# A graph network's edge loops: 391 groups instead of 392, the last seven written out

### Which function is being tuned?

```python
# first layer
hr  = einsum('ni,rio->rno', x, weight)                 # 3 relations
h   = segment_sum(hr[edge_type, src] * edge_weight[:, None], dst, 12500)
x   = layernorm(x + relu(h))
# second layer
m   = silu(concat([x[src], x[dst], edge_attr]) @ W1 + b1) @ W2 + b2
agg = segment_sum(m, dst, 12500) / clip(count, 1)[:, None]
gi  = concat([x, agg])
g, t = sigmoid(gi @ Wg + bg), tanh(gi @ Wt + bt)
x   = layernorm(x + layernorm(g * x + (1 - g) * t) * gamma + beta)
```

### Which lines change?

`GROUPS` becomes 391, the least that covers the edges. The loops run over 48 bodies, and the remaining seven groups are written out behind them on each engine, with the same steps. The last group has five tiles that hold edges, and GpSimd issues only those five gathers; the waits for it count five. TensorE and VectorE still work on eight tiles of that group: the last three hold what an earlier group left in the ring's buffer. Loads of edge data for groups that don't exist any more are left out. The cut diff (the steps of SyncE and ScalarE are turned into functions in the same way):

```diff
-GROUPS = -(-EDGES // (GE * STEPS)) * STEPS
+GROUPS = -(-EDGES // GE)
 BODIES = GROUPS // STEPS
-HALVES = GROUPS // HALF
+REST = GROUPS % STEPS
+LAST_TILES = -(-EDGES // P) - (GROUPS - 1) * GROUP
+HALVES = -(-GROUPS // HALF)
...
+def in_bodies(eng, step):
+    with eng.Fori(0, BODIES) as i:
+        for s in range(STEPS):
+            step(i, s, STEPS * i + s)
+    for s in range(REST):
+        step(BODIES, s, STEPS * BODIES + s)
+
+def is_last(i, s):
+    return i is BODIES and s == REST - 1
+
+def tiles_of(i, s):
+    return LAST_TILES if is_last(i, s) else GROUP
+
+def landed(i, s):
+    return 16 * (GROUP * (STEPS // RING * i + s // RING) + tiles_of(i, s))
...
-            def gather(s):
-                for u in range(GROUP):
+            def gather(s, tiles):
+                for u in range(tiles):
...
-            with pool.Fori(0, BODIES) as i:
-                for s in range(STEPS):
-                    g = STEPS * i + s
-                    if s % HALF == 0:
-                        pool.wait_ge(idx_ready, 2 * i + s // HALF + 1)
-
-                    wait_apart(pool, step_done, g + 3, passed)
-                    gather(s)
+            def step(i, s, g):
+                if s % HALF == 0:
+                    pool.wait_ge(idx_ready, 2 * i + s // HALF + 1)
+
+                wait_apart(pool, step_done, g + 3, passed)
+                gather(s, tiles_of(i, s))
+
+            in_bodies(pool, step)
...
-                    if s == 0:
+                if s == 0 and i is not BODIES:
...
-                        back(g - 1, s - 1)
-                    if s % HALF == 2:
-                        m = s // HALF
+                    back(g - 1, (s - 1) % STEPS)
+                m = s // HALF
+                if s % HALF == 2 and not (i is BODIES and m == 1):
...
-            back(GROUPS - 1, STEPS - 1)
+            in_bodies(dve, step)
+            back(GROUPS - 1, REST - 1)
...
-                    pe.wait_ge(gathered[s % RING], 16 * GROUP * (STEPS // RING * i + s // RING + 1))
+                pe.wait_ge(gathered[s % RING], landed(i, s))
...
-                    dve.wait_ge(gathered[s % RING], 16 * GROUP * (STEPS // RING * i + s // RING + 1))
+                dve.wait_ge(gathered[s % RING], landed(i, s))
```

More of the change, by code:

```diff
@@ L322, in _, with step @@
             nc.scalar.activation(keep["b2b"][:, :], fold_ps[:, 2 * D:4 * D], ACT.Copy)
-            with act.Fori(0, BODIES) as i:
-                for m in range(2):
-                    act.wait_ge(step_done, RING + 1 + STEPS * i + HALF * m + 1)
+            def step(i, s, g):
+                m = s // HALF
+                if s % HALF == 0 and not (i is BODIES and m == 1):
+                    act.wait_ge(step_done, RING + 1 + g + 1)
                     load(2 * i + m + 1, 1 - m)
+            in_bodies(act, step)
         @block.vector
@@ L372, in _, with step @@
             nc.vector.tensor_copy(b2_all[:, :], b2_sb[:, :].to_broadcast([P, P])).then_inc(b2_all_ready, 1)
[L373 to L379, removed]
-                    if s == 0:
-                        with dve.If(i > 0):
-                            back(g - 1, STEPS - 1)
-                    else:
-                        back(g - 1, s - 1)
-                    if s % HALF == 2:
-                        m = s // HALF
-                        prepare(None, 1 - m, i + 1 + m)
-                    dve.drain().then_inc(step_done, 1)
-            back(GROUPS - 1, STEPS - 1)
+            def step(i, s, g):
+                if s % HALF == 0:
+                    dve.wait_ge(dst_ready, 2 * i + s // HALF + 1)
+                lo, hi, base = block_range(nc, dve, rng, g)
+                one_hot(S[s % 2], rel[s % 2], rel_ready, g + 1, lo, s).then_inc(s_ready, 1)
+                if s == 0 and i is not BODIES:
+                    with dve.If(i > 0):
+                        back(g - 1, STEPS - 1)
+                else:
+                    back(g - 1, (s - 1) % STEPS)
+                m = s // HALF
+                if s % HALF == 2 and not (i is BODIES and m == 1):
+                    prepare(None, 1 - m, i + 1 + m)
+                dve.drain().then_inc(step_done, 1)
+            in_bodies(dve, step)
+            back(GROUPS - 1, REST - 1)
         @block.tensor
@@ L404, in aggregate, with step @@
                 return last
[L406 to L410, removed]
-                    pe.wait_ge(gathered[s % RING], 16 * GROUP * (STEPS // RING * i + s // RING + 1))
[L413 to L418, removed]
+            def step(i, s, g):
+                lo, hi, base = block_range(nc, pe, rng, g)
+                pe.wait_ge(s_ready, g + 1)
+                pe.wait_ge(gathered[s % RING], landed(i, s))
+                pe.wait_ge(acc_free, g + 1)
+                aggregate(acc, S[s % 2], s).then_inc(agg_done, 1)
+                with pe.If(lo < hi):
+                    with pe.Fori(lo + 1, hi + 1) as k:
+                        pe.wait_ge(sx_ready, base + k)
+                        aggregate(acc_x, S_x, s).then_inc(aggx_done, 1)
+            in_bodies(pe, step)
 def layer_norm_stats(nc, eng, src, stats, mv, step, n0, ready, passed):
@@ L676, in gather, with step @@
                     ).then_inc(gathered[s % RING], 16)
[L678 to L686, removed]
+            def step(i, s, g):
+                if s % HALF == 0:
+                    m = s // HALF
+                    pool.wait_ge(meta_loaded[m], 16 * (i + 1))
+                wait_apart(pool, h_added, g + 1, passed)
+                gather(s, tiles_of(i, s))
+            in_bodies(pool, step)
         @block.sync
@@ L692, in _, with step @@
                 sp.dma_start(w1e_sb[half * DE:(half + 1) * DE, half * D:(half + 1) * D], w1e).then_inc(w_loaded, 16)
[L693 to L700, removed]
+            def step(i, s, g):
+                sp.wait_ge(ea_used, g + 1)
+                sp.wait_ge(h_added, g + 1)
+                sp.dma_start(ea[s % RING][:, :], edges[ds(g), :, :].rearrange("o p e -> (o p) e")).then_inc(ea_loaded[s % RING], 16)
+                sp.dma_start(dst_all[s % RING][:, :], dst_row[ds(g), :].to_broadcast([P, GE])).then_inc(dst_loaded[s % RING], 16)
+            in_bodies(sp, step)
         @block.scalar
@@ L709, in _, with step @@
             act.wait_ge(a_ones, 2)
[L710 to L719, removed]
+            def step(i, s, g):
+                act.wait_ge(h_added, RING + g + 1)
+                nc.scalar.activation(A[s % 2][:, :, 0:D], pre[s % 2][:, :].rearrange("p (u f) -> p u f", u=GROUP),
+                                     ACT.Silu).then_inc(silu_done, 1)
+                m = s // HALF
+                if s % HALF == 1 and not (i is BODIES and m == 1):
+                    load(2 * i + m + 1, 1 - m)
+            in_bodies(act, step)
         @block.vector
@@ new lines, in _, with step @@
+            ranges = {}
+            def step(i, s, g):
+                if s == 0:
+                    ranges["now"] = block_range(nc, dve, rng, g)
+                blocks = ranges["now"]
+                lo, hi, base = blocks
+                dve.wait_ge(dst_loaded[s % RING], 16 * (STEPS // RING * i + s // RING + 1))
+                one_hot_T(ST, lo, s).then_inc(st_ready, 1)
+                with dve.If(lo < hi):
+                    with dve.Fori(lo + 1, hi + 1) as k:
+                        dve.wait_ge(hx_done, base + k - 1)
+                        one_hot_T(ST_x, k, s).then_inc(stx_ready, 1)
+                if s % HALF == 0:
+                    dve.wait_ge(dst_ready, 2 * i + s // HALF + 1)
+                one_hot(S[s % 2], rel[s % 2], rel_ready, g + 1, lo, s).then_inc(s_ready, 1)
+                if s > 0:
+                    back_prepare(ranges["before"], s - 1)
+                elif i is BODIES:
+                    back_prepare(block_range(nc, dve, rng, g - 1), STEPS - 1)
+                else:
+                    with dve.If(i > 0):
+                        back_prepare(block_range(nc, dve, rng, g - 1), STEPS - 1)
+                if s < STEPS - 1 and not is_last(i, s):
+                    following = block_range(nc, dve, rng, g + 1)
+                else:
+                    following = None
+                wait_apart(dve, h_ready, g + 1, passed)
+                with dve.If(lo < hi):
+                    wait_apart(dve, hx_done, base + hi, passed)
+                dve.wait_ge(gathered[s % RING], landed(i, s))
+                dve.wait_ge(silu_done, g + 1)
+                nc.vector.tensor_tensor(pre[s % 2][:, :], h_ps[s % 2], G[s % RING][:, :], ALU.add).then_inc(h_added, 1)
+                if s > 0:
+                    back(g - 1, ranges["before"], s - 1)
+                elif i is BODIES:
+                    back(g - 1, block_range(nc, dve, rng, g - 1), STEPS - 1)
+                else:
+                    with dve.If(i > 0):
+                        back(g - 1, block_range(nc, dve, rng, g - 1), STEPS - 1)
+                if s % HALF == 3:
+                    m = s // HALF
+                    prepare(1 - m, i + 1 + m)
```

(42 more changed lines are left out.)

### What does the profiler show before the change?

One profiled execution on the slowest core, in us unless ns is written; L12 is line 12 of the kernel. 1 busy time (PEld: TensorE's weight loads), 2 busy tenths in 40 slices (PEclk: granted clock), 3 DMA queues, 4 the chain that ended last, 5 costly groups with the idle time before them and its releaser, 6 DMA issues. The chain is left out here.

```text
span 8466.5 us, 102442 instructions
## 1 busy us (share of the span) xinstructions
PE 4880.0 (58%) x27788; PEld 4508.4 (53%) x27789; DVE 3338.8 (39%) x8472; ACT 715.3 (8%) x854; POOL 6190.5 (73%) x6354
## 2 busy tenths in 40 slices
PE   5333343444444444444567767777777777777764
PEld 3333333334444444444566666666666677767753
DVE  3223333333333333333533333334344444444459
ACT  1000000000000000000211111111111111111126
POOL 4777777777777777777377777777777777777774
PEclk7556656566666666666788888888888888898986
DMA  4222222222222222222544444444444444444432
GB/s 161 54 55 54 54 54 55 55 54 55 54 55 54 55 55 55 55 54 54 174 132 132 132 132 132 132 131 131 129 132 131 131 129 130 131 131 131 127 85 63
DMA packets 409015, 808.65 MB, mean 96 GB/s; under 512 B 158016, under 2 KB 196928, under 8 KB 406592
## 3 DMA queue, kind: packets, MB, share of 16 engines
q0 software_dynamic: 200704, 411.44, 18.9%
q1 hardware_dynamic: 133456, 336.68, 11.4%
q10 hardware_dynamic: 74352, 56.34, 2.2%
HBM read 759.02 MB, written 44.96 MB: 95 GB/s over the span
## 5 line engine op out<-in xcount | busy, mean ns | idle before, releaser
L673 POOL DMA_INDIRECT mG<-hs,mmeta_sb x3136 | 3024.6, 964 | 983.3 <-issue 951.6
L294 POOL DMA_INDIRECT G<-hr,idx x3136 | 2968.5, 947 | 1007.0 <-issue 935.0
L402 PE MATMUL ps<-G,S 128*128 128x128 f32 x6272 | 1332.3, 399 | 1943.5 <-DMA G<-hr,idx 1941.6
L402 PEld LDWEIGHTS ps<-G,S 128*128 128x128 f32 x6272 | 1255.7, 306 | 2012.4 <-issue 1466.9
L836 PE MATMUL ps<-Hd,ST 128*128 x6272 | 1097.0, 347 | 1049.5 <-DVE ST L739 1048.7
L836 PEld LDWEIGHTS ps<-Hd,ST 128*128 128x128 f32 x6272 | 1007.7, 252 | 1203.1 <-issue 1203.1
L806 DVE TENSOR_TENSOR pre<-ps,mG 128x1024 f32<-128x1024 f32 x392 | 479.9, 1224 | 2048.9 <-DMA mG<-hs,mmeta_sb 1954.1
L345 DVE TENSOR_SCALAR S<-iota_row,rel,w_sb 128x128 f32<-128x128 f32 x3136 | 854.0, 362 | 39.2 <-issue 24.8
L842 PE MATMUL ps<-A,mS 128*128 128x129 f32 x6272 | 854.2, 294 | 5.7 <-ACT A L714 5.7
L842 PEld LDWEIGHTS ps<-A,mS 128*128 128x128 f32 x6272 | 833.7, 213 | 5.9 <-ACT A L714 5.9
L830 PE MATMUL ps<-w1e_sb,ea 128*128 128x256 f32 x3136 | 743.4, 380 | 9.3 <-DMA ea<-in_edges 9.3
(11 more groups left out here) (111 smaller groups left out, 2594.6 us busy)
## 6 DMA issues: line engine op xcount, KB each, us to landing
dst_all<-in_dst_row SPq DMA_DIRECT2D x392, 512.0 KB
ea<-in_edges SPq DMA_DIRECT2D x392, 256.0 KB
G<-hr,idx POOLq DMA_INDIRECT x3136
mG<-hs,mmeta_sb POOLq DMA_INDIRECT x3136
hr<-hr_stage ACTq DMA_DIRECT2D x14, 1344.0 KB, 6.6
xT_sb<-in_xT SPq DMA_DIRECT2D x14, 448.0 KB, 4.6
x_in<-in_x SPq DMA_DIRECT2D x14, 448.0 KB, 5.2
x<-nx_sb ACTq DMA_DIRECT2D x14, 448.0 KB, 4.0
```

The costliest lines, as they stand in the source:

```text
L294: nc.gpsimd.indirect_dma_start(out=G[s % RING][:, u * P:(u + 1) * P], out_offset=None, in_=hr, in_offset=bass.IndirectOffsetOnAxis(ap=idx[ ...
L402: last = nc.tensor.matmul(out, onehot[:, u * P:(u + 1) * P], G[s % RING][:, u * P:(u + 1) * P], start=(u == 0), stop=(u == GROUP - 1))
L673: nc.gpsimd.indirect_dma_start(out=G[s % RING][:, u * P:(u + 1) * P], out_offset=None, in_=hs, in_offset=bass.IndirectOffsetOnAxis(ap=meta ...
```

### How fast was the old version?

| | before |
|---|---|
| median of 3 runs | 8467.12 us (8464.95 to 8468.14) |
| the profiled execution's own time | 8468.33 us |
| its span in the profile | 8466.5 us |
| GpSimd busy | 6190.5 us, 73% |
| TensorE busy | 4880.0 us, 58% |
| VectorE busy | 3338.8 us, 39% |
| ScalarE busy | 715.3 us, 8% |
| gathers of the first edge stage, first to last start | 102.8 to 4025.7 us |
| gathers of the second edge stage, first to last start | 4171.4 to 8150.6 us |

### What was predicted before the run?

The prediction took GpSimd's gathers to bound the kernel where the change acts. From 8467 us it took 33 us for earlier stage ends and added 5 us for loop exits: 8439 us, range 8428 to 8452 us.

### Did it help?

About level: a run takes 0.42% less time than it did.

The changed kernel takes 8431.19 us, the median of 5 runs (8426.49 to 8437.91), against 8466.09 us before, the median of 5 runs (8464.95 to 8468.14). The ratio is 0.9958, with a 95% interval of 0.9944 to 0.9973: 35 us, or 0.4%, off. The profiled execution took 8431.45 us, its span is 8429.6 us.

The account below looks back on a forecast made before the run.

Parts of the forecast that it names:

- GpSimd bounds both stages: Both edge stages: GpSimd issues 3136 gathers one after the other in each, 1.27 and 1.28 us apiece, while other engines wait.
- the first stage would end 14 us sooner: End of the first edge stage: last addition ends near 4022.9 us, where before it ended at 4037.20 us.
- the second 19 us sooner: End of the second edge stage: last addition can start near 8138.9 us instead of 8157.66 us.
- the cadence (28 us): Both edge stages: eleven fewer gathers in each would take off 13.9 + 14.1 = 28 us.
- the gathers of padding alone land late: End of the second edge stage: gathers of padding alone landed some 6 us after their issue, not 1.5.
- each loop's exit costs 2 to 3 us: Exits of both edge-stage loops: code run once on each engine costs 2 to 3 us each, 5 us in all, a guess.
- GpSimd might wait 21 us for new code at each exit: Both loop exits: 21.02 us idle paid in full gives 8476 us; held unlikely, 0.03 for a slower kernel.

### Why was the prediction right, and which of its terms was not?

The main cause of the 35 us is that GpSimd no longer gathers rows for padding at the end of the two edge stages. Eleven gathers fewer in each stage, three of group 390 and all eight of group 391, took the stages' ends from 65.4 to 40.9 us together, counted from the last gather of group 389 (the last full group), in a kernel that kept group 391 on the other engines (8436.57 us against 8466.02 us). Dropping that group on TensorE, VectorE and ScalarE as well took them to 32.1 us.

- That GpSimd bounds both stages, so that a gather less is time less: right. The gathers kept their cadence, 0.94 us and 0.30 us of idle time, up to the last one.
- That the first stage would end 14 us sooner and the second 19 us sooner, 33 us together, read from when group 390 was ready and not from the cadence (28 us): right in the sum. Measured 15.5 us and 17.8 us, 33.3 us. Two readings in it were off, in opposite directions. In the first stage TensorE's start on group 390, at 4020.35 us before, was taken as freed by the group before and not by a gather; it waited for that group's three padding gathers, which had landed at 4020.26 us. Without them TensorE went on without the 1.14 us of idle time, and the end came 1.2 us sooner than predicted. In the second stage the last addition started 3.3 us after the record of its last gather had ended, and not 1.5 us: a part of that gather landed 1.8 us behind the others, after a 16 KB packet of instructions.
- That the gathers of padding alone land late, and so weigh more than their cadence: right, and shown by a run that changed nothing but their sources. With the padding's sources spread over the table and nothing else changed, TensorE and VectorE went on 1.5 to 1.6 us after the last gather and not 6.2 to 6.5 us, the DMA engines' busy share stayed at 0.2 and not 0.9, and the ends were 9.5 us shorter (8456.38 us against 8466.02 us). The 33.3 us can thus be taken apart in this order: 9.5 us because padding read one row, 15.0 us (55.9 to 40.9) for issuing its gathers at all, 8.8 us for group 391 on the other engines. In another order the parts would be others, since that group's work was partly hidden behind its gathers, and each part is the difference of two profiled executions.
- That each loop's exit costs 2 to 3 us, 5 us in all: this is the term that failed. Measured at both exits: 0.30 us of GpSimd's idle time, as between any two gathers, so 0. With eight groups written out and nothing left out the kernel took 8461.5 us against 8466.02 us, an interval that holds no difference. Without this term the sum would have been 8434 us, against 8431 us measured. New code did have a price, at another place: the 1.8 us by which its packet held a part of the second stage's last gather, in the one execution that was profiled.
- That GpSimd might wait 21 us for new code at each exit, for 8476 us: it did not. Those 21 us stood between two stages, and 17.55 us still stand there. Before, 12.5 us of them were the wait for the stage's last addition and 8.6 us stood behind it; after, 8.8 us and 8.75 us. Nothing like them appeared at an exit.

The Trainium skill (Runtime: NRT & Kernel Launch, "Instruction fetch mechanics") says that instructions are prefetched in sequence and that a taken branch out of the window held forces a fetch and a stall. The code written out behind a loop is what follows it in the kernel; that GpSimd left both loops without a pause agrees with it, by the 0.30 us. Which engine's code was in the packet ahead of the late part the trace does not say.

### What carries over to other kernels?

Where one engine issues a stage's work item by item, read the price of the last items from the stage's end: when the item before would have been ready, and what waits for it there, not the mean cadence alone. Padding that is gathered costs twice, for the issue and, if all of it points to one row, for a late landing; leave it out, or point it to different rows where it must stay. A rest that doesn't fill the loop can be written out behind it: here GpSimd left the loops without a pause, and with nothing left out the kernel's time could not be told from before (8461.5 against 8466.02 us). The code of such a rest is fetched by DMA, and a packet of it can hold the transfer that a stage's end waits for: 1.8 us here.

### What did the runs show of the hardware?

Indirect DMAs that read one row 128 times were not expected to be slow. With padding at row 0 the DMA engines' busy share rose from 0.20 to 0.92 while they moved 39 GB/s and not 52, and the data of the last gather came 6.2 to 6.5 us after its record's end; with the sources spread it was 0.18 at 52 GB/s and 1.5 to 1.6 us. That the repeated row is the reason is shown, what in the memory it meets is not.

Instructions arrive by DMA beside the data, and their packets can hold data up. The changed kernel's page has 16 packets of 16 KB in one queue of instructions where the kernel before has 9. One of them, from 8119.63 to 8121.10 us, was followed at once by the last 4 KB of a gather whose other fifteen parts had landed by 8120.42 us; this part landed at 8122.20 us.
